# Loading and layer 0 attention as one pipeline, with two weight products made on chip

**Profiler page.** The page is one execution under the profiler, slowest core; times in us unless marked ns, Lnnn a source line. Parts: engine busy times, 40 slices in busy tenths (PEclk is TensorE's granted clock), DMA queues, the critical chain, the costliest instruction groups (busy, mean ns, idle before and its releaser), DMA issues. The chain is left out here.

```text
span 3341.4 us, 43557 instructions
## 1 busy us (share of the span) xinstructions
PE 2907.0 (87%) x15172; PEld 1706.8 (51%) x15172; DVE 1531.9 (46%) x3802; ACT 1170.1 (35%) x2231; POOL 837.2 (25%) x723
## 2 busy tenths in 40 slices
PE   5988888799999689986999999729889899978997
PEld 3544443233333479972333333327645555557997
DVE  2122225787787311127777777371255455441111
ACT  2112123155556423321444454422145344332331
POOL 0000000222310223331221200013256455533332
PEclk9999998799999799987999999858899999989998
DMA  3000000533331199964223231061300000018997
GB/s 110 1 0 0 0 7 12 101 66 73 58 58 21 58 313 327 321 192 93 52 52 52 52 49 20 14 244 36 95 7 1 4 1 1 1 54 299 322 321 215
DMA packets 225920, 309.20 MB, mean 93 GB/s; under 512 B 32886, under 2 KB 176144, under 8 KB 225712
## 3 DMA queue, kind: packets, MB, share of 16 engines
q1 hardware_dynamic: 205216, 272.99, 28.8%
q0 software_dynamic: 20496, 33.57, 4.4%
HBM read 258.97 MB, written 46.66 MB: 91 GB/s over the span
## 5 line engine op out<-in xcount | busy, mean ns | idle before, releaser
L1408 DVE CUSTOM_DVE_ANT_0 PS<-PS,L2a_biasq 128x512 f32<-128x512 f32 x512 | 346.3, 711 | 124.0 <-PE PS L1216 123.6
L1337 ACT ACTIVATE L2a_ex<-PS 128x1024 f32<-128x1024 f32 x256 | 261.5, 1025 | 315.0 <-PE PS L1272 314.9
L1411 DVE TENSOR_REDUCE L1a_mx<-PS 128x1 f32<-128x512 f32 x512 | 326.2, 684 | 54.8 <-PE PS L1216 51.7
L1337 ACT ACTIVATE L1a_ex<-PS 128x1024 f32<-128x1024 f32 x256 | 254.5, 1023 | 234.1 <-PE PS L1269 233.2
L3205 POOL TENSOR_SCALAR L3a_sm<-L3a_sm,L3a_rs 128x128 f32<-128x128 f32 (+3 forms) x256 | 273.6, 1092 | 241.5 <-DVE L3a_rs L3416 241.5
L1269 PE MATMUL PS<-L2a_qst,L2a_kst 99*128 99x512 bf16 x512 | 199.6, 390 | 3.7 <-DMA L2a_qst<-L2a_nT 3.7
L1272 PE MATMUL PS<-L2a_biask,identb 128*128 128x512 bf16 x512 | 198.5, 388 | 0.0
L1216 PE MATMUL PS<-L1a_kst,L1a_qst 96*128 96x512 bf16 x512 | 185.5, 399 | 13.5 <-DMA L1a_qst<-L1a_q_parts 12.4
L1216 PE MATMUL PS<-L2a_kst,L2a_qst 96*128 96x512 bf16 x512 | 183.7, 400 | 8.2 <-DVE L2a_mx L1408 6.1
L1943 ACT ACTIVATE L1f_hT<-PS,L1f_b 128x128 f32<-128x128 f32 x312 | 89.3, 368 | 219.6 <-PE PS L1901 219.6
L1269 PE MATMUL PS<-L1a_qst,L1a_kst 99*128 99x512 bf16 x512 | 153.5, 383 | 3.9 <-DMA L1a_qst<-L1a_nT 3.7
(11 more groups left out here) (561 smaller groups left out, 4866.6 us busy)
## 6 DMA issues: line engine op xcount, KB each, us to landing
L1f_w<-in_L_ffn_w_dram SPq DMA_DIRECT2D x78, 1024.0 KB, 7.9
L3f_w<-in_L_ffn_expert_w_dram SPq DMA_DIRECT2D x78, 1024.0 KB, 7.8
L1a_kst<-L1a_k_parts SPq DMA_DIRECT2D x96, 128.0 KB, 4.4
L2a_kst<-L2a_k_parts SPq DMA_DIRECT2D x96, 128.0 KB, 4.2
L2f_w<-in_L_ffn_fc1s_dram SPq DMA_DIRECT2D x8, 1024.0 KB
L2f_w<-in_L_ffn_fc2s_dram SPq DMA_DIRECT2D x8, 1024.0 KB
L1a_k_parts<-L1a_parts SPq DMA_DIRECT2D x8, 768.0 KB, 3.6
L1a_qst<-L1a_q_parts SPq DMA_DIRECT2D x96, 64.0 KB, 5.1
```

The lines of the kernel that those rows point to most:

```text
L1337: act.activation(ex[:, n % NE, :], scores[w % 2], ACT.Exp, scale=scale).then_inc(s_exp, 1)
L1408: ins = dve.tensor_tensor_reduce(o, o, biasq[:, q, half * 512:(half + 1) * 512], 1.0, -3e38, ALU.add, ALU.max, mx[:, q, h, half:half + 1])
L1411: ins = dve.reduce_max(mx[:, q, h, half:half + 1], o, AX.X)
```

**Old kernel.**

| what | value |
|---|---|
| time, median of 3 runs | 3353.74 us (3350.91 to 3354.24) |
| profiled execution: its own time, its span | 3343.09 us, 3341.4 us |
| busy in the span: PE, DVE, ACT, POOL | 87%, 46%, 35%, 25% |
| mean granted TensorE clock | 0.925 of full speed |
| profile rows of ctx transposes (L167) in TensorE | 9.3 us, x64 |

**Reference program.**

```python
# x = x + _L0_xattn_ref(_layernorm(x), ctx_1024, ...)
kv = ctx @ W_kv + b_kv;  k, v = kv[..., :256], kv[..., 256:]
q = _q @ W_q + b_q
scores = jnp.einsum('bqh,bkh->bqk', q, k)       # one head of 256, no scale, no mask
attn = jax.nn.softmax(scores, axis=-1)
out = jnp.einsum('bqk,bkh->bqh', attn, v)
hidden = jax.nn.gelu(out @ W1 + b1, approximate=False)   # W1 256 x 1024
return hidden @ W2 + b2                                  # W2 1024 x 256
```

**Change tried.** Loading and attention become one block, `opening`, unrolled over the batches and driven by one list of work that TensorE, ScalarE and VectorE all walk in order. The scores are taken as (xn Wq Wk^T + small) ctx^T, so keys are not made; `wm` = Wq Wk^T and the bias terms are made on chip once. The probabilities multiply the raw context, so values are not made; Wv W1 (`wf`) and b1 + bv W1 (`b1f`) are made once and serve the hidden layer. A per-query sum `cs` is added to the maximum with its sign turned and taken off again by one VectorE instruction. b2 is added to X by GpSimd, which also normalises the rows of batches 1 to 3. The exponentials wait for the turning of the tile two before rather than for its copy. Context, x and weights are loaded in pieces with their own semaphores, x of batch 0 and Wq first. `head_projections`, which nothing calls, is taken out.

```diff
-        load_stage(K)
-        layers = (lambda: single_head_attention(K),
+        if 0 not in stages:
+            load_stage(K)
+        layers = (lambda: opening(K),
...
+    work = [("wt", "q"), ("wt", "k")] + rows_turned(0) + [("m",), ("small",)] + queries(0) + turning(0)
+    work += [("s", 0, 0), ("wt", "v"), ("s", 0, 1), ("wf", 0, 0)] + probs(0, 0)
+    work += [("s", 0, 2), ("wf", 0, 1)] + probs(0, 1) + [("s", 0, 3), ("wf", 1, 0), ("wf", 1, 1)] + probs(0, 2)
+    work += [("b1",)] + turning(1) + rows_turned(1) + probs(0, 3) + queries(1) + outcome(0)
+    for b in range(B):
+        n = b + 1
+        work += [("h", b, m) for m in range(FT)]
+        if n == B:
+            work += [("y", b, q) for q in range(QT)]
+            continue
+        work += [("s", n, 0), ("y", b, 0), ("s", n, 1), ("y", b, 1)] + probs(n, 0)
+        work += [("s", n, 2), ("y", b, 2)] + probs(n, 1) + [("s", n, 3), ("y", b, 3)] + probs(n, 2)
+        work += (turning(n + 1) + rows_turned(n + 1) if n + 1 < B else []) + probs(n, 3)
+        work += (queries(n + 1) if n + 1 < B else []) + outcome(n)
+    def emptied_by_act(j):
+        return j[0] in ("q", "h") or j[0:2] == ("c", 0)
...
+        A = Flow([PS[:, 0, :], PS[:, 1, :]], sem("a0_act_full"), sem("a0_act_free"))
+        V = Flow([PS[:, 2, :], PS[:, 3, :]], sem("a0_dve_full"), sem("a0_dve_free"))
         scores = [PS[:, 4:6, :], PS[:, 6:8, :]]
...
+                sp.dma_start(X[:, 0:QT, :], x[:, 0:QT, :]).then_inc(x0_in, 16)
+                sp.dma_start(wq[:], t["L0_xattn_W_q"].rearrange("(k p) n -> p k n", p=P)).then_inc(wq_in, 16)
+                sp.dma_start(wkv[:], t["L0_xattn_W_kv"].rearrange("(k p) n -> p k n", p=P)).then_inc(wkv_in, 16)
...
+                sp.dma_start(X[:, QT:NT, :], x[:, QT:NT, :]).then_inc(x1_in, 16)
+                context(0)
+                sp.dma_start(w1[:], t["L0_xattn_W1"].rearrange("(k p) n -> p k n", p=P)).then_inc(w1_in, 16)
+                context(1)
...
+                            pool.tensor_scalar(xn[:, k, :], X[:, n, :], mv[:, n, 0:1], rstd[:, n:n + 1], ALU.subtract, ALU.mult).then_inc(xn_s, 1)
+                    x = X[:, b * QT:(b + 1) * QT, :]
+                    pool.wait_ge(*rows_of(b))
+                    pool.tensor_tensor(x, x, b2[:, None, :].broadcast_to([P, QT, D]), ALU.add).then_inc(b2_s, 1)
...
+                    elif j[0] == "m":
+                        for a in range(DT):
+                            for m in range(DT):
+                                mm = pe.matmul(o[:, a * D:(a + 1) * D], wT["q"][:, m, a * P:(a + 1) * P], wT["k"][:, m, :],
...
+                        for i, (left, right) in enumerate(sides + [(bqw[:], bk)]):
+                            for m in range(DT):
+                                mm = pe.matmul(o[:, i:i + 1], left[:, m, :], right[:, m:m + 1], start=(m == 0), stop=(m == DT - 1), skip_group_check=True)
...
+                        for m in range(DT):
+                            mm = pe.matmul(o, wT["v"][:, m, a * P:(a + 1) * P], w1[:, m, half * 512:(half + 1) * 512], start=(m == 0), stop=(m == DT - 1))
...
+                                mm = pe.matmul(o[:, f:f + 1], w1[:, m, f * P:(f + 1) * P], bv[:, m:m + 1], start=(m == 0), stop=(m == DT - 1),
...
+                            mm = pe.matmul(o, wm[:, k, m * P:(m + 1) * P], xT[:, k, :], start=(k == 0), stop=(k == DT - 1))
+                    elif j[0] == "cs":
+                        V.wait_done(pe, 0, atV["small",])
+                        for q in range(QT):
                             for k in range(DT):
...
+                                mm = pe.matmul(o[:, q:q + 1], xT[:, k, q * P:(q + 1) * P], small[:, DT + k:DT + k + 1], start=(k == 0), stop=(k == DT - 1),
...
+                        for k in range(KT):
+                            mm = pe.matmul(o, raw[:, b * KT + k, m * P:(m + 1) * P], pT[:, k, :], start=(k == 0), stop=(k == KT - 1))
...
+                    if n >= 2:
+                        V.wait_full(act, 0, atV["r", (n - 2) // QT, (n - 2) % QT, 1])
...
+                    elif not emptied_by_act(j):
+                        if open_ and j[0] == "r" and j[1:3] == open_[0]:
+                            scale(*open_.pop(0))
+                        empty(j)
+                        if open_ and j[0] in ("y", "wt", "wf"):
+                            scale(*open_.pop(0))
```

More of the change, by code:

```diff
@@ L193, in _ @@
             sp.wait_ge(stored, 16)
[L196 to L211, removed]
@@ L214, in single_head_attention, with opening, turning, rows_turned @@
-def single_head_attention(K):
-    nc, t, sb, sem, PS, X, ctxT = (K[n] for n in ("nc", "t", "sb", "sem", "PS", "X", "ctxT"))
[L217 to L222, removed]
+def opening(K):
+    nc, t, sb, sem, PS, X, ctxT = (K[n] for n in ("nc", "t", "sb", "sem", "PS", "X", "ctxT"))
+    ident, identb, ones, eps = K["ident"], K["identb"], K["ones"], K["eps"]
+    def turning(b):
+        return [("c", b, g, f) for g in range(2) for f in range(DT)]
+    def rows_turned(b):
+        return [("t", b, f) for f in range(DT)]
+    def queries(b):
+        return [("q", b, m) for m in range(DT)] + [("cs", b)]
+    def probs(b, q):
+        return [("r", b, q, u) for u in range(2)]
+    def outcome(b):
+        return [("o", b, m) for m in range(DT)]
+    work = [("wt", "q"), ("wt", "k")] + rows_turned(0) + [("m",), ("small",)] + queries(0) + turning(0)
[14 more added lines that the diff above has]
+        return j[0] in ("q", "h") or j[0:2] == ("c", 0)
+    by_act = [j for j in work if emptied_by_act(j)]
+    by_dve = [j for j in work if not emptied_by_act(j) and j[0] != "s"]
+    atA = {j: n for n, j in enumerate(by_act)}
+    atV = {j: n for n, j in enumerate(by_dve)}
@@ L230, in single_head_attention @@
-        qT = sb(c, "a0_qT", [P, DT, S]); kT = sb(c, "a0_kT", [P, DT, SK]); v = sb(c, "a0_v", [P, KT, D])
+        bk = sb(c, "a0_bk", [P, DT]); bq = sb(c, "a0_bq", [P, DT]); bv = sb(c, "a0_bv", [P, DT]); b1 = sb(c, "a0_b1", [P, FT])
+        b2 = sb(c, "a0_b2", [P, D]); bqw = sb(c, "a0_bqw", [P, DT, P])
+        wT = {n: sb(c, "a0_w%sT" % n, [P, DT, D]) for n in ("q", "k", "v")}
+        wm = sb(c, "a0_wm", [P, DT, D]); wf = sb(c, "a0_wf", [P, DT, F]); small = sb(c, "a0_small", [P, 5]); b1f = sb(c, "a0_b1f", [P, FT])
@@ L236, in single_head_attention @@
[L236 to L240, removed]
+        st = sb(c, "a0_st", [P, NT, 6]); mv = sb(c, "a0_mv", [P, NT, 2])
@@ new lines, in opening @@
+        std = sb(c, "a0_std", [P, NT]); rstd = sb(c, "a0_rstd", [P, NT])
+        cs = sb(c, "a0_cs", [P, QT]); nmax = sb(c, "a0_nmax", [P, QT]); bias = sb(c, "a0_bias", [P, QT])
+        total = sb(c, "a0_sum", [P, QT]); rsum = sb(c, "a0_rsum", [P, QT])
+        (x0_in, x1_in, wq_in, wkv_in, b_in, w1_in, w2_in, made, idm, wide_s, ch_s, mv_s, std_s, rstd_s, xn0_s, xn_s, b2_s,
+         s_full, s_max, s_exp, p_norm) = (sem("a0_" + n) for n in (
+            "x0_in", "x1_in", "wq_in", "wkv_in", "biases_in", "w1_in", "w2_in", "constants_made", "ident_made", "bq_spread", "dve_chain",
+            "var_ready", "std_ready", "rstd_ready", "first_rows_ready", "rows_ready", "out_bias_added",
+            "scores_full", "max_ready", "exp_done", "probs_scaled"))
@@ L241, in single_head_attention, with rows_of @@
+        ctx_in = [sem("a0_ctx%d_in" % b) for b in range(B)]
+        A = Flow([PS[:, 0, :], PS[:, 1, :]], sem("a0_act_full"), sem("a0_act_free"))
+        V = Flow([PS[:, 2, :], PS[:, 3, :]], sem("a0_dve_full"), sem("a0_dve_free"))
         scores = [PS[:, 4:6, :], PS[:, 6:8, :]]
-        N_W = 16 * 9
+        def rows_of(b):
+            return (xn_s, b * QT) if b else (xn0_s, QT)
         with nc.Block() as block:
@@ L245, in _, with context @@
             def _(sp):
[L246 to L257, removed]
+                def context(b):
+                    sp.dma_start(raw[:, KT * b:KT * (b + 1), :], t["ctx_1024"][b].rearrange("(k p) d -> p k d", p=P)).then_inc(ctx_in[b], 16)
@@ new lines, in _ @@
+                x = t["x"].rearrange("b (k p) d -> p (b k) d", p=P)
+                sp.dma_start(X[:, 0:QT, :], x[:, 0:QT, :]).then_inc(x0_in, 16)
+                sp.dma_start(wq[:], t["L0_xattn_W_q"].rearrange("(k p) n -> p k n", p=P)).then_inc(wq_in, 16)
+                sp.dma_start(wkv[:], t["L0_xattn_W_kv"].rearrange("(k p) n -> p k n", p=P)).then_inc(wkv_in, 16)
+                for dst, src in ((bk[:], t["L0_xattn_b_kv_cols"][:, 0:DT]), (bv[:], t["L0_xattn_b_kv_cols"][:, DT:2 * DT]),
+                                 (bq[:], t["L0_xattn_b_q_cols"]), (b1[:], t["L0_xattn_b1_cols"]),
+                                 (b2[:], t["L0_xattn_b2"].rearrange("(a n) -> a n", a=1).broadcast_to([P, D]))):
+                    sp.dma_start(dst, src).then_inc(b_in, 16)
@@ L259, in _ @@
+                sp.dma_start(X[:, QT:NT, :], x[:, QT:NT, :]).then_inc(x1_in, 16)
+                context(0)
+                sp.dma_start(w1[:], t["L0_xattn_W1"].rearrange("(k p) n -> p k n", p=P)).then_inc(w1_in, 16)
```

(284 more changed lines are left out.)

255 lines of the change are left out of this document (2 added, 253 removed).

**Predicted.** TensorE was taken to bound the kernel where the change acts. Savings of 71 (net work), 25 (softmax waits) and 18 us (start) summed to 114 us, so 3240 us, 8 times in 10 between 3222 and 3268.

**Outcome.** New time over old: 0.9569, so faster.

The changed kernel takes 3205.34 us (median of 4 runs, 3200.96 to 3211.97) against 3352.32 us before, measured again beside it: ratio 0.9569, 95% interval 0.9543 to 0.9594. It is faster by 147 us, more than was forecast.

A forecast was written before the change was run, and what follows sets the result against it.

The forecast's parts named there:

- what overlapping the batches is worth: Softmax of layer 0 attention: next batch's score tiles between output tiles save 25 of TensorE's 34.5 us waits for scaled probabilities.
- Work removed and added: TensorE's layer 0 attention products: 99.1 us removed (keys, values, two biases), about 28 us added, net 71 us saved.
- The start: Kernel start: weight transposes begin near 8 to 10 us instead of TensorE waiting until about 42.6; about 18 us saved.
- The strongest way to a slower time: VectorE emptying some 75 tiles falls 1.7 us behind at each: 128 us lost, about 3368 us; slower given 0.02.

**Why the prediction was wrong.**

The direction, the bound (TensorE) and all three sources of the gain (work left out, batches overlapped, an earlier start) were right. The size was not: 114 us were forecast, 147 came (139.9 of them in the traces of the stage; the rest was not traced to a cause, and the runs of the new kernel alone spread over 11 us), and 3205 us lies below the range.

**What the change gains, by cause.** The main cause is work that TensorE no longer does, 64.4 us net, with overlap of the batches close behind, 48.8 us. Making keys and values again in the changed kernel costs 54.3 us. Leaving the 48 one-row bias products out of the kernel before saves 39.0 us. The new products (the weight products, their transposes and the one-column products) are busy for about 28.9 us in the changed kernel, which is read from its trace and was not run alone. That is 54.3 + 39.0 - 28.9 = 64.4 us of work. Putting back the order of the kernel before in the changed one costs 48.8 us, and letting TensorE wait for all loads 20.1 us. Together 133.3 of 139.9 us, though these runs started from different kernels, so that the close sum is no proof of each part. The other 6.6 us were not run alone; batch 0 kept its new softmax order when the order was put back, and of the 34.5 us of softmax waits before only 28.4 us came back.

**The step that failed: what overlapping the batches is worth.** The prediction priced it at 25 of the 34.5 us of waits for scaled probabilities, and left the short waits before dependent products and the clock as they were. With the order alone put back, the cost was 48.8 us. Three things were missing:
- The clock, the largest. In the kernel with the old order TensorE waited up to 2.5 us at a time, and among these waits its granted clock fell from full speed to 0.50 of it (from 2.4 to 1.2 GHz): a score tile behind the first such wait of a batch took 5.24 us instead of 3.60, and the clock was 0.50 in the 5 us in which the last of them ended and the output products began. The same 1048 records were busy for 315.2 us instead of 299.0, so 16.2 us of the 48.8 are slower products. About 3 of the 16.2 stand in batch 0, behind the one-column products of `b1f` and not behind a softmax wait. The Trainium skill, "TensorE: Matmul & The Clock Gate", section "Loop structure matters more than you think", says that the order of the loops decides whether products stay at the high clock. The trace agrees, with the 16.2 us here.
- The softmax waits vanished whole, 34.5 us and not 25, in batch 0 as well, where the weight products stand between the score tiles.
- Of the short waits only the one before the hidden layer stayed, as forecast (3.4 us, then 3.5). The four others, 13.3 us together, became 0.9 before the outputs, 0.9 before the output tiles, 0.7 before the scores and none before the queries, since other tiles now stand between a product and the copy that it needs. But 6.4 us of new short waits came before the transposes, which wait for a bank to be emptied, so the net gain is 4.3 us.

These three, 16.2, 9.5 and 4.3 us, make up 30.0 us beyond the 25 that were forecast. The stage as a whole gained 25.9 us more than forecast, less than these 30.0, since the work left out came 6.6 us below its own forecast.

**Work removed and added: 71 us forecast, 64.4 measured.** The forecast of 99.1 us for the products of keys, values, value bias and output bias was near: putting keys and values back and leaving the biases out gave 54.3 + 39.0 = 93.3 us. Its parts were not. A one-row bias product widened the pitch of output tiles (from the start of one to the start of the next) from 3.45 to 4.28 us, 0.83 us each, where its own busy time is 0.69. A part of it showed as busy time of the neighbouring value products, 36.2 us with the bias products and 28.3 without. A single row does not make the weight load short: 182 ns for one row by 128 columns against 189 for 128 rows. The Trainium skill, the page "TensorE: Matmul & The Clock Gate", section "LDWEIGHTS (loading the stationary operand)", says that a load's time follows the columns and not the rows. The trace agrees, with these 182 and 189 ns. The estimate of 28 us for the added products was right to 1 us; the one-column ones took about 15.5 of the 17 allotted, at about 0.27 us each instead of 0.3.

**The start: 18 us forecast, 20.1 measured with TensorE held back until all loads were in.** The sum was near, its figures less so, and two errors cancelled by luck. The first key product before began at 37.8 us and not at 42.6: the wait of 12.6 us began at 25.1 us, not at 30. The first transposes after began at 5.8 us, not at 8 to 10, and the waits behind them were 3.0 us, not 5. By the two traces the waits at the start fell from 28.5 us (15.9 and 12.6) to 8.8, which is 19.7.

**The strongest way to a slower time did not come.** VectorE might have fallen behind in its one fixed order of emptying tiles. TensorE's waits for an emptied bank are 1.2 us at most, but for one of 2.4 us at the start. With keys and values made again in the changed kernel, 32 more tiles to empty (half of them VectorE's) added 54.3 us where their products were busy for 56.5.

**What to carry to other kernels.**

Where TensorE is the limit, price a gap between dependent products twice: as the wait, and as the lower clock of the dense products behind it, read from how long equal products take in different stretches. Putting independent tiles of the next batch into the gaps then gains more than the wait column shows (48.8 us here, of which 16.2 were clock). Price a product to be removed by the pitch that it adds to its neighbours, not by its own row.

**What the runs showed of the hardware that had not been expected.**

With the old order of work put back, waits of at most 2.5 us went with a drop of the granted clock to 0.50. The clock also fell where TensorE had no gap. In the changed kernel the one-column products of `b1f` leave TensorE busy for 4.00 of 4 us, and the clock is 0.54. With keys and values made again, transposes follow them without a gap, and the clock is 0.50 there. Both stretches come with their neighbours, first of the changed kernel, then of the one with keys and values made again (stretch, its us, busy time of PE, PEld, DVE, ACT and POOL, granted clock, DMA share, GB/s):

```profile
56.00:60.00 4.00, 4.00 (x22) 4.00 (x22) 0.00 (x0) 0.00 (x0) 0.00 (x0) 0.54 0.00 0
60.00:64.00 4.00, 3.71 (x18) 3.01 (x18) 2.26 (x5) 0.00 (x0) 0.00 (x0) 0.60 0.00 0
64.00:68.00 4.00, 3.78 (x20) 2.48 (x21) 3.15 (x5) 0.00 (x0) 2.53 (x3) 1.00 0.02 4
```

```profile
68.00:72.00 4.00, 4.00 (x34) 3.83 (x32) 1.00 (x2) 0.00 (x0) 0.00 (x0) 0.92 0.00 0
72.00:76.00 4.00, 4.00 (x20) 3.52 (x19) 1.97 (x4) 0.00 (x0) 0.00 (x0) 0.50 0.00 0
```

Leaving these products out was not tried, so that they are the cause is not shown.

A product with one row of weights adds 0.83 us between output tiles, where one with 128 rows and the same 256 columns takes 0.43 (eight in 3.45 us). Its weight load is no longer than theirs (182 against 190 ns); why the product takes twice as long was not tried.
